# Attention and tree feed-forward over 32 rows: loops written out, carriers of waits removed

**Profile.** One profiled execution on the slowest core, in us unless ns is written; L12 is line 12 of the kernel. 1 busy time (PEld: TensorE's weight loads), 2 busy tenths in 40 slices (PEclk: granted clock), 3 DMA queues, 4 the chain that ended last, 5 costly groups with the idle time before them and its releaser, 6 DMA issues.

```text
span 1004.4 us, 43567 instructions
## 1 busy us (share of the span) xinstructions
PE 980.4 (98%) x14486; PEld 912.2 (91%) x14486; DVE 781.4 (78%) x3405; ACT 847.2 (84%) x3049; POOL 623.8 (62%) x909
## 2 busy tenths in 40 slices
PE   5799999999999999999999999999999999999997
PEld 4699999999999999999999999999999999999996
DVE  4788787888787887787878777878877877877864
ACT  4788888888888888888888888888888888888883
POOL 1566666666666666666666666666666666566663
PEclk9899999999999999999999999999999999999999
DMA  4000000000000000000000000000000000000000
GB/s 136 7 8 14 7 12 6 11 11 11 6 11 6 11 11 11 6 12 6 11 11 11 6 11 6 11 11 11 6 12 6 11 11 11 6 10 7 6 8 12
DMA packets 23504, 12.46 MB, mean 12 GB/s; under 512 B 4592, under 2 KB 22768, under 8 KB 23408
## 3 DMA queue, kind: packets, MB, share of 16 engines
q1 hardware_dynamic: 23408, 11.55, 4.8%
HBM read 7.35 MB, written 4.19 MB: 11 GB/s over the span
## 4 chain that ended last, share of the span: by engine, by line
PE 94%; DVE 2%; ACT 2%; issue 1%; DMA 1%; SPq 0%; DVEq 0%; ACTq 0%
PE ps_s L333 16%; PE ps_s L346 16%; PE ps_w L418 9%; PE ps_t L287 8%; PE ps_x L396 8%; PE ps_o L396 6%; PE ps_t L288 6%; PE ps_t L289 6%; PE ps_x L287 5%; PE ps_x L289 4%; PE ps_x L288 4%; PE ps_w L458 2%; PE ps_x L448 2%; ACT p_sb L753 1%; PE ps_w L426 1%
## 5 line engine op out<-in xcount | busy, mean ns | idle before, releaser
L863 POOL TENSOR_TENSOR p_sb<-p_sb,inv 128x256 f32<-128x256 f32 (+1 forms) x512 | 413.6, 829 | 341.0 <-DVE inv L581 341.0
L753 ACT ACTIVATE p_sb<-p_sb,low 128x128 f32<-128x128 f32 (+1 forms) x1024 | 456.0, 452 | 31.9 <-DVE low L590 30.8
L590 DVE CUSTOM_DVE_ANT_0 p_sb<-ps_s,mask 128x128 f32<-128x128 f32 (+1 forms) x1024 | 298.8, 352 | 118.5 <-PE ps_s L333 95.2
L346 PE MATMUL ps_s<-ident,p_sb 128*128 128x128 f32 x1536 | 209.3, 273 | 0.0
L333 PE MATMUL ps_s<-qk 64*64 64x256 f32 (+3 forms) x4096 | 200.3, 309 | 0.3 <-ACT qk L765 0.3
L753 ACT ACTIVATION_READ_ACCUMULATOR p_sb<-p_sb,low 128x1 f32 x1024 | 200.5, 196 | 0.0
L396 PE MATMUL ps_x<-pt_sb,v_sb 64*64 64x64 f32 (+2 forms) x2560 | 190.0, 271 | 1.7 <-DVE pt_sb L576 1.1
L396 PE MATMUL ps_o<-pt_sb,v_sb 64*64 64x64 f32 (+2 forms) x2560 | 188.4, 271 | 0.8 <-PE ps_o L396 0.8
L346 PEld LDWEIGHTS ps_s<-ident,p_sb 128*128 128x128 f32 x1536 | 173.9, 140 | 0.5 <-DVE low L590 0.2
L764 ACT ACTIVATE qk<-ps_t,nbq 128x256 f32<-128x256 f32 x256 | 119.7, 468 | 59.2 <-PE ps_t L289 57.9
L396 PEld LDWEIGHTS ps_x<-pt_sb,v_sb 64*64 64x64 f32 x2560 | 153.8, 133 | 10.2 <-issue 7.7
(11 more groups left out here) (89 smaller groups left out, 1766.4 us busy)
## 6 DMA issues: line engine op xcount, KB each, us to landing
xin<-in_x SPq DMA_DIRECT2D x64, 64.0 KB, 2.3
out<-res SPq DMA_DIRECT2D x64, 64.0 KB, 2.1
wqt<-in_wq_t SPq DMA_DIRECT2D x2, 256.0 KB, 3.2
wkt<-in_wk_t SPq DMA_DIRECT2D x2, 256.0 KB, 4.3
wv_f<-in_wv SPq DMA_DIRECT2D x1, 512.0 KB, 6.3
bv_b<-in_bv SPq DMA_DIRECT2D x1, 512.0 KB, 7.9
wo_f<-in_wo SPq DMA_DIRECT2D x1, 512.0 KB, 4.1
lvt<-in_leaf_values_t SPq DMA_DIRECT2D x1, 128.0 KB, 3.0
```

The costliest lines, as they stand in the source:

```text
L346: last = nc.tensor.transpose(ps_s[p % 2][h][:, n * P:(n + 1) * P], p_sb[p % PBUF][:, h, n * P:(n + 1) * P], ident[:])
L590: last = V.tensor_tensor_reduce(p_sb[p % PBUF][:, h, lo:hi], ps_s[p % 2][h][:, lo:hi], mask[:, lo:hi], 1.0, MASKED, ALU.add, ALU.min, low[ ...
L753: last = A.activation(p_sb[p % PBUF][:, h, lo:hi], p_sb[p % PBUF][:, h, lo:hi], ACT.Exp, bias=low[p % LBUF][:, h, t:t + 1], scale=-1.0, ac ...
L863: last = G.tensor_tensor(s[:, :, lo:hi], s[:, :, lo:hi], r[:, :, t:t + 1].to_broadcast([P, 2, hi - lo]), ALU.mult)
```

**Old kernel.**

| what | before |
|---|---|
| time, median of 3 | 1004.72 us (1004.54 to 1005.63) |
| profiled execution | 1006.19 us, its span 1004.4 us |
| TensorE busy (matmul) | 980.4 us, 98%, 14486 matmuls |
| VectorE / ScalarE / GpSimd busy | 781.4 / 847.2 / 623.8 us |
| mean granted TensorE clock | 0.995 |
| chain that ended last | PE 94%, DVE 2%, ACT 2% |
| instruction queues 14 and 8 | 81 and 15 packets, 0.66 and 0.25 MB |

**Reference program.**

```python
x = residual                                  # (32, 256, 128) float32: 32 rows of 256 tokens
xn = layernorm(x)
Q, K, V = (einsum('hmd,bsm->bshd', W, xn) + b for W, b in ((W_Q, b_Q), (W_K, b_K), (W_V, b_V)))
QK = where(causal, -inf, einsum('bqhd,bkhd->bhqk', Q, K))          # 16 heads of 64
attn = einsum('bhqk,bkhd->bqhd', softmax(QK / 8), V)
attention = einsum('em,bqe->bqm', W_O, attn.reshape(32, 256, 1024)) + b_O
gate = sigmoid((xn @ Wq.T) @ routers.T)       # 255 nodes of a binary tree of depth 8
leaf_prob = product of g or 1 - g from the root to each of 256 leaves
ffn = (leaf_prob @ leaf_values) @ Wout_w.T + Wout_b
out = x + attention + ffn
```

**Modification.** All loops are gone: each engine's program is written out for all 32 rows, and every count waited for is a constant. The increments `scores_begun`, `attending_begun` (TensorE) and `waits_over` (VectorE, in the masks and the row statistics) are gone, and the last wait stands at the first instruction of real work. The order of the work and all other waits are as before.

```diff
-        def wait(eng, s, n, turn, per_row):
+        def wait(eng, s, n):
             if n > 0:
-                eng.wait_ge(s, count(n, turn, per_row))
-
-        def run(eng, slot, rows):
-            turns = (BATCH - FIRST_ROW - 1) // rows
-            for q in range(FIRST, FIRST_ROW * QUADS):
-                slot(q, None)
-            with eng.Fori(0, turns) as turn:
-                for q in range(FIRST_ROW * QUADS, (FIRST_ROW + rows) * QUADS):
-                    slot(q, (turn, rows))
-            for q in range((FIRST_ROW + turns * rows) * QUADS, LAST + 1):
-                slot(q, None)
+                eng.wait_ge(s, n)
+
+        def run(slot):
+            for q in range(FIRST, LAST + 1):
+                slot(q)
...
-            turns = (BATCH - 4) // 2
-            with sp.Fori(0, turns) as turn:
-                for b in range(2):
-                    load_x(b + 3, (turn, 2))
-                    store(b, (turn, 2))
-            for b in range(2 * turns, BATCH):
+            for b in range(BATCH):
                 if b + 3 < BATCH:
-                    load_x(b + 3, None)
-                store(b, None)
+                    load_x(b + 3)
+                store(b)
...
-            def scores(p, turn):
+            def scores(p):
...
-                pe.sem_inc(scores_begun, 1)
...
-                    wait(pe, half_attended, 4 * (q + 1), turn, 4 * QUADS)
-                pe.sem_inc(attending_begun, 1)
+                    wait(pe, half_attended, 4 * (q + 1))
...
-                wait(dve, s_done, 4 * (p + 1), turn, 4 * PAIRS)
-                dve.sem_inc(waits_over, 1)
+                wait(dve, s_done, 4 * (p + 1))
...
-                wait(dve, half_stats, b + 1, turn, 1)
-                dve.sem_inc(waits_over, 1)
+                wait(dve, half_stats, b + 1)
```

More of the change, by code:

```diff
@@ L232, in load, with load_x, store @@
                 sp.dma_start(dst, src).then_inc(s, 16)
-            def load_x(b, turn):
-                wait(sp, res_made, b - 1, turn, 1)
-                row = count(b, turn, 1)
+            def load_x(b):
+                wait(sp, res_made, b - 1)
                 for parts, u in halves:
-                    sp.dma_start(xin[b % 2][parts, :, :], x_v[bass.ds(row, 1), :, u, :]
+                    sp.dma_start(xin[b % 2][parts, :, :], x_v[bass.ds(b, 1), :, u, :]
                                  .rearrange("b p u m -> (b p) u m")).then_inc(x_in[b % 2], 16)
-            def store(b, turn):
-                wait(sp, out_made, b + 1, turn, 1)
-                row = count(b, turn, 1)
+            def store(b):
+                wait(sp, out_made, b + 1)
                 for parts, u in halves:
-                    sp.dma_start(out_v[bass.ds(row, 1), :, u, :].rearrange("b p u m -> (b p) u m"),
+                    sp.dma_start(out_v[bass.ds(b, 1), :, u, :].rearrange("b p u m -> (b p) u m"),
                                  res[b % 2][parts, :, :]).then_inc(stored[b % 2], 16)
-            load_x(0, None)
+            load_x(0)
             for i in range(2):
@@ L315, in _ @@
             SECOND_TILE = ((1, 3, (0, 2 * P), P), (0, 2, (0, 3 * HALF), P))
-            def scores(p, turn):
+            def scores(p):
                 i = p % 2
-                wait(pe, qk_kept, p + 1, turn, PAIRS)
+                wait(pe, qk_kept, p + 1)
                 if p == 1:
@@ L322, in scores @@
                 for h in range(2):
-                    wait(pe, pt_kept[h], p - 2 * (T_LAG + 1) + 1, turn, PAIRS)
+                    wait(pe, pt_kept[h], p - 2 * (T_LAG + 1) + 1)
                     if p < 2 * (T_LAG + 1):
-                        wait(pe, low_made[h], p - 1, turn, PAIRS)
-                pe.sem_inc(scores_begun, 1)
+                        wait(pe, low_made[h], p - 1)
                 for products in FIRST_TILE, SECOND_TILE:
@@ L338, in scores, with transpose_probabilities @@
                                 last.then_inc(s_done, 1)
-            def transpose_probabilities(p, turn):
-                wait(pe, p_scaled, p + 1, turn, PAIRS)
+            def transpose_probabilities(p):
+                wait(pe, p_scaled, p + 1)
                 for h in range(2):
-                    wait(pe, low_made[h], min(p + 2 * T_LAG + 1, 2 * SLOTS), turn, PAIRS)
+                    wait(pe, low_made[h], min(p + 2 * T_LAG + 1, 2 * SLOTS))
                     for n in range(BLOCKS // P):
@@ L348, in transpose_probabilities, with project @@
                     last.then_inc(pt_done[h], 1)
-            def project(p, turn):
+            def project(p):
                 b, n = p // PAIRS, p % PAIRS
                 if n == 0:
-                    wait(pe, xt_split, b + 1, turn, 1)
+                    wait(pe, xt_split, b + 1)
                 if b == 0 and n % WP == 0:
                     pe.wait_ge(wqk_split, 2 * (n // WP + 1))
-                wait(pe, qk_kept, p, turn, PAIRS)
+                wait(pe, qk_kept, p)
                 for side in range(2):
@@ L366, in _, with attend @@
             SEEN_BY = (((0, 0, HALF), (0, P, 2 * P), (1, P, 2 * P)), ((0, 0, 2 * P), (1, 3 * HALF, 2 * P)))
-            def attend(q, half, turn):
+            def attend(q, half):
                 b, n = q // QUADS, 2 * (q % QUADS)
@@ L404, in attend, with project_out @@
                                 last.then_inc(pv_done if half else half_attended, 1)
-            def project_out(q, turn):
+            def project_out(q):
                 b, n, i = q // QUADS, 2 * (q % QUADS), q % 2
-                wait(pe, at_split, 2 * (q + 1), turn, 2 * QUADS)
+                wait(pe, at_split, 2 * (q + 1))
                 if q == 0:
@@ L413, in project_out @@
                 if n == 0:
-                    wait(pe, out_made, b, turn, 1)
+                    wait(pe, out_made, b)
                 for k, (w, at) in enumerate(((wo_hi, at_hi), (wo_lo, at_hi), (wo_hi, at_lo))):
@@ L421, in project_out, with transpose_out @@
                 last.then_inc(wo_done, 1)
-            def transpose_out(b, turn):
-                wait(pe, sum_kept, b + 1, turn, 1)
+            def transpose_out(b):
+                wait(pe, sum_kept, b + 1)
                 for t in range(QT):
@@ L427, in transpose_out, with gate_logits @@
                 last.then_inc(out_done, 1)
-            def gate_logits(b, turn):
+            def gate_logits(b):
                 if b == 0:
                     pe.wait_ge(rw_split, 1)
-                wait(pe, v_kept, QUADS * b + 2, turn, QUADS)
-                wait(pe, at_split, 2 * (QUADS * b + 1 - V_LAG) + 1, turn, 2 * QUADS)
+                wait(pe, v_kept, QUADS * b + 2)
+                wait(pe, at_split, 2 * (QUADS * b + 1 - V_LAG) + 1)
                 for t in range(QT):
@@ L439, in gate_logits, with transpose_leaves @@
                 last.then_inc(logits_done, 1)
[L441 to L445, removed]
+            def transpose_leaves(b):
+                wait(pe, leaf_made, b + 1)
+                wait(pe, v_kept, min(QUADS * (b + 1) + 1, SLOTS))
+                wait(pe, at_split, 2 * (QUADS * (b + 1) - V_LAG) + 1)
                 for c in range(LC):
@@ L450, in transpose_leaves, with leaves_out @@
                 last.then_inc(leaft_done, 1)
-            def leaves_out(b, turn):
+            def leaves_out(b):
                 if b == 0:
                     pe.wait_ge(lw_split, 1)
-                wait(pe, leaft_split, b + 1, turn, 1)
+                wait(pe, leaft_split, b + 1)
                 for c in range(LC):
@@ L460, in leaves_out, with transpose_x @@
                 last.then_inc(leaves_done, 1)
-            def transpose_x(b, turn):
-                wait(pe, xn_made, b + 1, turn, 1)
-                wait(pe, v_kept, QUADS * b, turn, QUADS)
+            def transpose_x(b):
+                wait(pe, xn_made, b + 1)
+                wait(pe, v_kept, QUADS * b)
                 for t in range(QT):
@@ L468, in transpose_x, with values @@
                 last.then_inc(xt_done, 1)
-            def values(b, n, turn):
+            def values(b, n):
                 if n == 0:
-                    wait(pe, xt_split, b + 1, turn, 1)
-                    wait(pe, at_split, 2 * (QUADS * b - 1 - V_LAG) + 1, turn, 2 * QUADS)
+                    wait(pe, xt_split, b + 1)
+                    wait(pe, at_split, 2 * (QUADS * b - 1 - V_LAG) + 1)
                 elif n == 1:
-                    wait(pe, leaft_split, b, turn, 1)
+                    wait(pe, leaft_split, b)
                     if b == 0:
@@ L479, in values @@
                 elif n == 2:
-                    wait(pe, tanh_made, b + 1, turn, 1)
+                    wait(pe, tanh_made, b + 1)
                 else:
-                    wait(pe, v_kept, QUADS * b + n, turn, QUADS)
-                    wait(pe, at_split, 2 * (QUADS * b + n - 1 - V_LAG) + 1, turn, 2 * QUADS)
+                    wait(pe, v_kept, QUADS * b + n)
+                    wait(pe, at_split, 2 * (QUADS * b + n - 1 - V_LAG) + 1)
                 if b == 0 and n == 0:
```

(96 more changed lines are left out.)

212 lines of the change are left out of this document (102 added, 110 removed).

**After the run.** Faster: a run takes 0.77% less time than it did.

The changed kernel takes 996.13 us (median of four, 995.6 to 999.12) against 1004.63 us; the ratio is 0.9923, interval 0.9906 to 0.9940. The profiled execution took 999.12 us, the longest of the four, so distances inside its trace are compared here, not its span.

What follows compares the result with a forecast made beforehand. The prediction took TensorE's closely following matmuls to bound the kernel. From 1004.7 us it took 7 us for constant counts in waits and 2 us for dropped carriers, giving 996 us, range 986 to 1006 us.

Steps and rivals of the forecast that it cites:

- TensorE bounds the kernel, so savings elsewhere are off the path: In a loop stretch TensorE is busy 30.00 of 30.00 us, VectorE 24.16, ScalarE 26.13; only TensorE's matmul spacing counts.
- Constants in TensorE's waits save 0.06 us a slot: Three TensorE stretches from first attending to projection shrink by 0.06 us a slot; over 116 slots 7 us.
- The written-out rows of the kernel before as a sample of the change: Stretches of 0.57, 0.57, 0.69 us in the loop take 0.56, 0.54, 0.67 written out; rest of slot shows no such difference.
- Carriers worth 2 us, on TensorE: Ahead of the even scores, 0.21 us against a usual 0.12; at most 11.5 us, mostly change of matmul shape, 2 counted.
- A wait at the mask itself delays it by 0.03 us (the way to a slower kernel): Waits at matmuls or masks cost some 0.03 us at four places in 128 slots: 15 us, giving 1013; chance slower 0.16.
- The sum: Whole kernel: 1004.7 less 7 us for constant counts and 2 us for carriers gives 996 us.
- Instruction fetch keeps up: Fetching the longer program should keep up, since TensorE's written-out stretch at 60 to 90 us is busy 29.97 of 30.

**Why the time came out as predicted, though its main steps were wrong.**

The prediction was 996 us: 7 us saved by constants in TensorE's waits and 2 us by leaving out its carriers (the increments that nobody waits for). The measured 996.13 us lies on it, by luck. The main cause is another: **all of the gain comes from VectorE's and ScalarE's programs, and none that shows from TensorE's.** With TensorE left as it was, loop, registers and carriers, and VectorE, ScalarE and GpSimd written out without VectorE's carriers, the kernel took 994.97 us. Of that, ScalarE's part is its copy of the projections, which TensorE's odd scores wait for: it starts 0.11 us after the even scores and not 0.18, and ScalarE's loop put back alone costs 4.5 us (999.48 us). VectorE's part is its loop and its carriers together, which put back cost 6.4 us (1001.35 us). And writing out pays only without **VectorE's carrier ahead of the masks**: everything written out with all carriers took 1008.79 us, 4 us more than before, and with VectorE's carriers alone put into the changed kernel it took 1006.61 us, 10.5 more than without.

- **TensorE bounds the kernel, so savings elsewhere are off the path: wrong.** This was the step that failed. TensorE is busy 30 of 30 us in a stretch, by records whose ends are modelled, but its odd scores wait for ScalarE's copy and its gate logits for VectorE's split of the attended values. With VectorE's carriers left out and nothing else altered (ScalarE, VectorE and GpSimd written out in both, TensorE in its loop with registers and carriers in both) the kernel fell from 1006.00 to 994.97 us. VectorE is busy only 78% of the span, and still increments of nothing ahead of its masks cost 11 us there, because the way from the even scores over eight masks and the split to the next product in the shared bank has no slack.
- **Constants in TensorE's waits save 0.06 us a slot: wrong engine.** The prediction took three stretches on TensorE, from the first half of attending over the odd scores and the second half to the projection, and expected them to shrink with TensorE's program. They did shrink in the changed kernel, from 0.58, 0.57 and 0.69 us to 0.55, 0.54 and 0.67. But with TensorE alone written out they stayed long (1005.65 us), and with TensorE left in its loop and the others written out they shrank. Putting ScalarE's loop back alone brings them back in three slots of four, and lengthens two of these, the one with the leaf transposes and the one with the gate logits: the copy of the projections starts 0.18 us after the even scores and not 0.11, and the odd scores wait for it. VectorE's loop with its carriers lengthens the slot with the leaf transposes by 0.09 us and the last of the row by 0.07.
- **The written-out rows of the kernel before as a sample of the change: misread.** In those rows all engines were written out, so they could not tell which one mattered. And they still held the carriers. The prediction found no other difference in the rest of the slot, but there was one: the three stretches were 0.06 us shorter in all, and the gate logits came 0.81 us after the transposes and not 0.70. The whole slot took 7.66 us, against 7.63 in the loop. Read over the whole slot, those rows say that writing out alone gains nothing, and so it is: everything written out with all carriers kept took 1008.79 us, 0.4% more than before.
- **Carriers worth 2 us, on TensorE: mis-sized and misplaced.** The step from the last matmul of the projection to the even scores is 0.20 us without a carrier and 0.21 with; the change of tile shape may be the reason, but no run tried it. The carriers of VectorE are worth 10.5 us in the written-out kernel. Those of TensorE cost 4.4 us in a written-out program (1000.55 us) and no time that shows in its loop, where with them the kernel took 994.97 us.
- **A wait at the mask itself delays it by 0.03 us (the way to a slower kernel): the sign is the other one.** No run shows that 0.03 us. Written out, the first mask starts 1.19 us after the even scores with the carrier and 1.08 without. In both the wait for the scores ends after 0.94 us, in an instruction of VectorE's sequencer. With the carrier a second such instruction stands between it and the mask, which has the increment and two waits that ended earlier; without, the mask comes next. In the loop, too, the wait for the scores is the last one before the mask, though it stands at the carrier, and the mask starts at 1.10 us. So the cost is not that of the increment alone but of an instruction behind the wait that ends last.
- **The sum.** A row took 30.22 us before and 29.95 after, 0.27 less; over 29 to 32 rows that is 8 to 9 us, against 8.5 measured. The prediction had 4 x 0.06 = 0.24 us a row and 2 us more. The equal size is chance: the third slot gained nothing (7.20 us in both, bound by VectorE, whose first mask there starts right behind its previous instruction, 1.24 us after the scores), and the slot with the leaf transposes gained 0.15 us, more than twice the 0.06, in part because the turn of VectorE's loop is gone too.
- **Instruction fetch keeps up: nearly right.** 1.92 MB came over queue 8 and not 0.25. All written out without carriers the time is 996.13 us, with TensorE's loop and its carriers kept 994.97 us; the two intervals overlap.

ScalarE's copy fits what the Trainium skill, "Perfetto Trace Analysis", section "Per-engine timelines", states: VectorE's and ScalarE's instructions are decoded and pushed into a wait queue before their semaphore is met, while an instruction of the sequencer alone waits in the sequencer. In the loop the copy's wait for the projections stands at an instruction of the sequencer, written out at the copy itself, which then starts 0.08 us earlier. No trace here shows the queue itself.

The Trainium skill, "Runtime: NRT & Kernel Launch", section "Instruction fetch mechanics", says that a taken branch beyond the current window stalls the fetch. For VectorE this case agrees with a cost at the turn (its mask is 0.19 us later there); TensorE's turn of some 450 matmuls shows none (0.21 us, as elsewhere).

What stays open: what VectorE's carriers cost in its loop; which start in the last slot VectorE's loop delays; and what now and then holds up kernels in which TensorE is written out with its carriers. In part it is VectorE's normalization, which in six slots of three such kernels took 1.14 to 1.23 us and not 0.34, each time with a product of GpSimd starting within 0.11 us behind it.

**What to carry to other kernels.**

An engine with idle time can still set the pace where a short chain runs through it once a slot: ask which instruction of the busy engine waits for it, and measure from the trigger to that instruction, not the share of busy time. On VectorE and ScalarE look in the trace at which instruction each wait ended up, and keep other instructions from standing between the wait that ends last and the work: a second sequencer instruction ahead of VectorE's mask cost 0.11 us here, the wait ahead of ScalarE's copy instead of at it 0.08 us. When two forms of a program stand in one trace, compare whole periods, since a gain at three places may be paid back at a fourth.

**What the runs showed that I had not expected.**

- A register count or loop of TensorE costs nothing in this kernel (994.97 us with both kept), while ScalarE's, in the same form, costs 4.5 us.
- A bare semaphore increment ahead of VectorE's masks costs 0.11 us written out (1.19 against 1.08 us after the scores), where it brings a second instruction behind the wait for the scores. In the loop, with register counts, it is itself the instruction that waits for them, and the mask starts at 1.10 us.
- The fastest kernel measured, 994.97 us, is the one with TensorE left as it was.
